# Moving ScalarE's context exponential ahead of the shared-bank copies in each head's slot

## The chip, the cores and the metric

The kernel runs on one core of a Trainium2 chip. The metric is the device time of one execution in microseconds, and the time of a kernel is the median of its runs. The engines are TensorE (PE, with its weight loads shown apart as PEld), VectorE (DVE), ScalarE (ACT), GpSimd (POOL) and SyncE (SP), which here issues most of the DMAs.

## What is computed

32 batches of 256 tokens with 256 channels go through a gated cross-attention block and then through a top-2 mixture of 8 experts. Only the first part matters here:

```python
qkv = (layernorm(x) @ w_qkv.T).reshape(B, N, 3, H, D).transpose(2, 0, 3, 1, 4)   # H = 16 heads of D = 16
k = concatenate([extra_k, k], axis=2)      # 77 context keys beside the 256 of the sequence
v = concatenate([extra_v, v], axis=2)
attn = softmax(einsum('bhnd,bhmd->bhnm', q * scale, k))
out = einsum('bhnm,bhmd->bhnd', attn, v)
x = x + tanh(g_xattn) * (out @ w_proj.T + b_proj)
```

## The kernel before

The attention part is a software pipeline written out by hand. Its unit is a slot: one head of one batch, 16 slots to a batch, 512 heads in all. Every engine has its own `body(b)`, which loops over the 16 slots `h` and asks, by `due(b, h, slot)` and `head_due(b, h, lag)` (lines 71 to 83), which steps of the batches around `b` fall into this slot. Engines meet only through semaphores, and each engine works through its own list strictly in order.

**TensorE** (body at line 929) does in every slot, in this order: `scores` of a head 12 heads ahead (two matmuls into one of two `pair` banks, after the wait on `maxed`); `turned_scores` of the next head (line 837); then, in 12 of the 16 slots, one third of `values` (the product with v, into `o_ps`); and last the one step of `USES` that falls into the slot. These steps all use the one shared PSUM bank `misc`: `row` in slot 0, `neg2` in 1, `v` in 2, `back1` in 3, `x` in 4, `neg3` in 5, `o` in 6, `router` in 7, `q` in 8, `neg0` in 9, `proj` in 10, `k` in 11, `back0` in 12, `neg1` in 13, none in 14, `count` in 15 (the table's slots taken modulo 16). A step waits until the bank is emptied of the step before (`emptied`). The core of `turned_scores` is:

```python
wait(pe, self_exp, g)                 # ACT has done the self exponential of the head before
for k in (0, 1):
    last = mm(self_ps[...], kst[...], qst[...], True, True)
last.then_inc(self_scored, 1)
wait(pe, ctx_exp, g)                  # ACT has done the context exponential of the head before
mm(ctx_ps[0:NC, 0:N], kst[...], qst[...], True, True).then_inc(ctx_scored, 1)
```

There is one `self_ps` bank and one `ctx_ps` bank, so both matmuls of a head wait for the exponentials of the head before, which read those banks.

**ScalarE** (body at line 717) does in slot `h`, in this order: the self exponential of head `h` (line 724, `p<-self_ps`); then what is due: it copies the `misc` bank out (`take`, lines 711 to 715, and the copy of `v` at line 737), copies `o_ps` to `oTs` (line 752, slots 3 and 11, before the steps `back1` and `back0`), takes the router's exponential (line 760), casts expert weights (line 766, slots 7, 8 and 13); and last the context exponential of head `h` (line 771, `p<-ctx_ps`). A `take` waits for `filled`, which TensorE raises at the very end of its slot before.

**VectorE** (body at line 1205) has one row maximum per head (line 1086, which raises `maxed`) and, between them, layer norms, the evacuation of `back0`, `back1` and `proj` (lines 1097 and 1185) and the router's chain of small steps (`route`, line 1103). GpSimd splits values into two halves of float16 and scatters rows; SyncE moves q, k and the maxima through DRAM to turn them. After the 32 batches comes the part of the experts, which the change doesn't touch.

Of the kernel before, what the change touches and what calls it, by code (L numbers as in the profile page):

```python
# [6 lines left out]
ACT = mybir.ActivationFunctionType  # L7
AX = mybir.AxisListType.X

B, N, C, NC = 32, 256, 256, 77  # L10
H, D = 16, 16
# [30 lines left out]
def use(b, name):  # L42

    t = USES[name]
    steps = [-((o - t) // 16) for o in USES.values()]
    if isinstance(b.n, int):
        return sum(max(0, min(B, b.n + k)) for k in steps)
    return b.n * len(USES) + sum(steps)
# [22 lines left out]
def due(b, h, slot):  # L71

    if slot % H != h:
        return None
    n = b.shift(-(slot // H))
    return None if isinstance(n.n, int) and not 0 <= n.n < B else n


def head_due(b, h, lag):

    s = (h - lag) % H
    n = due(b, h, s + lag)
    return n and (n, s)
# [20 lines left out]
def flamingo_block(nc, x, ctx_kT, ctx, g_xattn, g_ffn, wqkvT, wprojT, b_proj, router_w, gate_w, up_w, down_w, out):  # L104
# [7 lines left out]
    with ctx_stack:  # L112
# [3 lines left out]
        def sem(name):  # L116
            return ctx_stack.enter_context(nc.semaphore(name))
# [4 lines left out]
        ctx_ps = ctx_stack.enter_context(nc.psum_tensor("ctx_ps", [128, 512], F32))  # L122
# [119 lines left out]
        with ExitStack() as att_stack:  # L242
            def att(name, shape, dt=F32):
                return att_stack.enter_context(nc.sbuf_tensor(name, shape, dt))
# [3 lines left out]
            p = att("p", [128, 8, 3, N])  # L248
# [55 lines left out]
        self_scored, ctx_scored, self_exp, ctx_exp = sem("self_scored"), sem("ctx_scored"), sem("self_exp"), sem("ctx_exp")  # L304
# [16 lines left out]
        def v_view(par, k0, k1, rows=128):  # L321

            return va[0:rows, par, k0:k1, 0:H * (D + 1)].rearrange("p k (h d) -> p k h d", h=H)
# [4 lines left out]
        class Chain:  # L328
# [16 lines left out]
            def wait(self):  # L345
                self.eng.wait_ge(self.s, self.base + self.n)
# [359 lines left out]
        @block.scalar  # L706
        def _(act):
            act.wait_ge(s_const, 208)
            act.activation(tgx[:], tgx[:], ACT.Tanh).then_inc(s_tanh, 1)
            act.activation(tgf[:], tgf[:], ACT.Tanh).then_inc(s_tanh, 1)  # L710
            def take(b, name, dst, rows=128, cols=512, scale=None):
                act.wait_ge(filled, use(b, name) + 1)
                src = misc[0:rows, 0:cols]
                last = act.copy(dst, src) if scale is None else act.mul(dst, src, scale)
                last.then_inc(emptied, 1)

            def body(b):
                for h in range(H):
                    if bh := head_due(b, h, 0):
                        n, s = bh  # L720
                        g = n.n * H + s
                        act.wait_ge(self_scored, g + 1)
                        wait(act, pv_done, 4 * n.n + s // 4 - 1)
                        act.activation(p[:, s % 8, 0:2].rearrange("p k q -> p (k q)"), self_ps[:], ACT.Exp).then_inc(self_exp, 1)  # L724
                    if n := due(b, h, USES["x"] + 1):
                        wait(act, x_split, n.n)
                        take(n, "x", xT[:])
                    if n := due(b, h, USES["q"] + 1):
                        wait(act, q_split, n.n)
                        take(n, "q", qf[:])  # L730
                    if n := due(b, h, USES["k"] + 1):
                        wait(act, k_split, n.n)
                        take(n, "k", kf[:])
                    if n := due(b, h, USES["v"] + 1):
                        act.wait_ge(filled, use(n, "v") + 1)
                        wait(act, pv_done, 4 * (n.n - 1))
                        act.copy(v_view(n.par, 0, 2)[:, :, :, 0:D], misc[:].rearrange("p (t h d) -> p t h d", t=2, h=H)).then_inc(emptied, 1)
                    for j in range(4):
                        if n := due(b, h, USES[f"neg{j}"] + 1):
                            if j < 2:  # L740
                                wait(act, max_saved[j], 32 * n.n)
                            else:
                                act.wait_ge(max_saved[j % 2], 32 * n.n + 16)
                            take(n, f"neg{j}", negs[:, j % 2], rows=8, cols=128, scale=1.0 / MSCALE)
                    for g, slot in enumerate(OT_SLOT):
                        if n := due(b, h, slot):
                            act.wait_ge(pv_done, 4 * n.n + 2 * g + 2)
                            if g:
                                act.wait_ge(filled, use(n, "back0") + 1)
                            elif not (isinstance(n.n, int) and n.n == 0):  # L750
                                act.wait_ge(filled, use(n.prev(), "back1") + 1)
                            act.copy(oTs[:], o_ps[:]).then_inc(ot_out, 1)
                    if n := due(b, h, USES["o"] + 1):
                        wait(act, o_split, n.n)
                        take(n, "o", oT[:])
                    if n := due(b, h, USES["row"] + 1):
                        take(n, "row", xn2T[:].rearrange("p k t -> p (k t)"))
                    if n := due(b, h, USES["router"] + 2):
                        act.wait_ge(emptied, use(n, "router") + 1)
                        act.activation(ex[:], lg[:], ACT.Exp).then_inc(ex_ready, 1)  # L760
                    for k in range(3):
                        if n := due(b, h, W_HIGH[k]):
                            act.wait_ge(w_scaled, 3 * n.n + k + 1)
                            if k == 0:
                                wait(act, s_wst[n.par], 16 * n.half)
                            act.copy(wout[:, n.par, k], wst[:, n.par, k]).then_inc(w_high, 1)
                    if bh := head_due(b, h, 0):
                        n, s = bh
                        g = n.n * H + s
                        act.wait_ge(ctx_scored, g + 1)  # L770
                        act.activation(p[0:NC, s % 8, 2], ctx_ps[0:NC, 0:N], ACT.Exp).then_inc(ctx_exp, 1)  # L771

            batches(act, body)

            def turned_high(t):
                act.wait_ge(et_filled, t.n + 1)
                act.copy(eTh[:, t.par].rearrange("p k t -> p (k t)"), misc[:]).then_inc(et_hi, 1)

            def high(t, c):
                u = t.n * 8 + c  # L780
                act.wait_ge(mult_done, u + 1)
                act.copy(hh[:, c % 4], h32[:, c % 2]).then_inc(hhi_done, 1)  # L782

            def tile(t):
                first = isinstance(t.n, int) and t.n < 0
                last = isinstance(t.n, int) and t.n == NT
                if first:
                    return turned_high(t.next())
                for c in range(8):
                    if not last:  # L790
                        u = t.n * 8 + c
                        act.wait_ge(gu_filled, u + 1)
                        wait(act, mult_done, u - 1)
                        act.activation(sg[:, c % 2], bank[c % 4 // 2][:, c % 2, 0:TS], ACT.Silu, scale=1.0 / WS).then_inc(silu_done, 1)  # L794
                    if c == 0 and not (isinstance(t.n, int) and t.n == 0):
                        high(t.prev(), 7)
                    if c and not last:
                        high(t, c - 1)
                    if c == 4 and not last:
                        turned_high(t.next())  # L800

            tiles(act, tile)
# [659 lines left out]
```

## Time and profile before

| | |
|---|---|
| median of 3 runs | 2796.71 us (2792.99 to 2799.23) |
| the profiled execution | 2772.68 us, its span 2770.9 us |
| attention part (matmuls of `ctx_ps` for heads) | until about 1516 us of the span |
| busy over the span | PE 90%, PEld 58%, DVE 55%, ACT 39%, POOL 33% |
| mean granted TensorE clock | 0.813 |

The profile gives times of one execution. In a timeline row the columns are the start in us from the span's start, the duration, the engine, the line, the operation, the tile written and the tiles read, and how many instructions are merged; in brackets stands how long the engine was idle just before, and what released it. Nearly all matmuls are recorded at one helper's line (807), so they are told apart by their tiles. A granted clock of 1.00 is 2.4 GHz, 0.50 is 1.2 GHz.

### The profile page before, as it was taken

The page shows a single profiled execution, that of the slowest core. Times are in us where ns is not written, and L with a number is a line of the kernel's source. Part 1 is how long each engine was busy: PE and PEld are TensorE (multiplying, and loading weights), DVE is VectorE, ACT ScalarE, POOL GpSimd, SP SyncE. Part 2 cuts the span into 40 slices and gives each one's busy share as a digit, 9 for nine tenths or more (in the row PEclk, how much of TensorE's full clock was granted, in tenths as well). Part 3 has the DMA queues.
Part 4 walks back from the last instruction along what each step waited for, and adds up shares of the span by engine and source line. Part 5 has one row for each costly group of instructions (what it writes and reads, how often), then busy time and mean ns, then how long its engine had stood idle before and what let it go on. Part 6 is the DMA issues. An engine that isn't in the chain of part 4 may idle for free. (4 is left out here: it accounts for less than half of the span.)

```text
span 2770.9 us, 59840 instructions
## 1 busy us (share of the span) xinstructions
PE 2481.7 (90%) x19217; PEld 1616.8 (58%) x19217; DVE 1515.2 (55%) x4724; ACT 1082.8 (39%) x2748; POOL 917.1 (33%) x870
## 2 busy tenths in 40 slices
PE   3888888888888988888889596999999999999998
PEld 1333333434343433343333475888888888888887
DVE  3354655555455555555554585555555555555555
ACT  1444444444444444444444132333333333333333
POOL 4344454454445444444443102211121121112112
PEclk8676786677667666776675698999999999999999
DMA  3333433333334333433331402424323324242412
GB/s 90 93 106 99 115 108 104 102 111 108 102 102 111 100 109 99 113 102 109 98 111 62 164 17 31 124 33 125 93 63 80 76 32 123 34 121 34 125 31 31
DMA packets 215649, 248.98 MB, mean 90 GB/s; under 512 B 56866, under 2 KB 198947, under 8 KB 215587
## 3 DMA queue, kind: packets, MB, share of 16 engines
q1 hardware_dynamic: 188994, 212.53, 25.9%
q0 software_dynamic: 26592, 35.67, 7.3%
q8 instruction: 34, 0.56, 0.1%
q14 instruction: 29, 0.23, 0.0%
HBM read 326.22 MB, written 101.22 MB: 154 GB/s over the span
## 5 line engine op out<-in xcount | busy, mean ns | idle before, releaser
L807 PE MATMUL pair<-eTh,wb 128*128 128x256 f16 x4544 | 684.0, 273 | 1.5 <-DVE eTl L1313 1.5
L1086 DVE TENSOR_REDUCE negall<-pair 128x2 f32<-128x666 f32 x512 | 425.3, 837 | 172.7 <-PE pair L807 172.5
L794 ACT ACTIVATE sg<-pair 128x256 f32<-128x256 f32 x568 | 217.6, 383 | 714.4 <-PE pair L807 714.4
L1400 DVE TENSOR_TENSOR h<-sg,pair 128x256 f32<-128x256 f32 x568 | 239.0, 421 | 464.3 <-ACT sg L794 463.4
L692 POOL DMA_INDIRECT out<-y,toki x130 | 202.0, 1554 | 837.4 <-DVE y L1323 785.6
L807 PEld LDWEIGHTS pair<-eTh,wb 128*128 128x128 f16 x4544 | 445.9, 99 | 53.1 <-DVE eTl L1313 1.9
L807 PE MATMUL pair<-eTl,wb 128*128 128x256 f16 x2272 | 434.9, 273 | 0.0
L724 ACT ACTIVATE p<-self_ps 128x512 f32<-128x512 f32 x512 | 303.7, 593 | 257.9 <-PE self_ps L807 255.9
L807 PE MATMUL o_ps<-p,va 128*32 128x256 f32 (+1 forms) x3072 | 342.2, 530 | 0.0
L807 PE MATMUL pair<-kst,qst 48*128 48x333 f16 x1024 | 306.6, 393 | 30.3 <-DVE negall L1086 19.5
L807 PE MATMUL ctx_ps<-qst,kst 49*77 49x256 f16 x512 | 184.8, 361 | 122.2 <-ACT p L771 121.9
L807 PE MATMUL self_ps<-qst,kst 49*128 49x256 f16 x1024 | 258.7, 345 | 2.9 <-ACT p L724 1.4
L807 PE MATMUL o_ps<-wb,hh 128*128 128x256 f16 x1120 | 230.3, 273 | 20.5 <-DVE hl L1318 20.5
L807 PEld LDWEIGHTS pair<-eTl,wb 128*128 128x128 f16 x2272 | 222.8, 98 | 26.1
L1318 DVE TENSOR_TENSOR hl<-h,hh 128x256 f16<-128x256 f32 x568 | 236.9, 417 | 0.1
L807 PE MATMUL ctx_ps<-wb,hh 128*128 128x256 f16 x1152 | 235.4, 272 | 1.3 <-ACT hh L782 0.7
L807 PEld LDWEIGHTS ctx_ps<-qst,kst 49*77 49x77 f16 x512 | 67.3, 131 | 284.7 <-ACT p L771 275.9
L782 ACT CAST hh<-h 128x256 f16<-128x256 f32 x568 | 225.3, 397 | 0.2 <-DVE h L1400 0.2
L771 ACT ACTIVATE p<-ctx_ps 77x256 f32<-77x256 f32 x512 | 191.6, 374 | 0.4
L807 PEld LDWEIGHTS pair<-kst,qst 48*128 48x128 f16 x1024 | 61.5, 101 | 175.1 <-issue 120.7
L807 PE MATMUL ctx_ps<-wb,hl 128*128 128x256 f16 x576 | 156.9, 272 | 0.0
L807 PE MATMUL o_ps<-wb,hl 128*128 128x256 f16 x560 | 153.2, 273 | 0.0
(252 smaller groups left out, 3546.3 us busy)
## 6 DMA issues: line engine op xcount, KB each, us to landing
wb<-wsplit SPq DMA_DIRECT2D x73, 3072.0 KB, 12.1
wsplit<-wout SPq DMA_DIRECT2D x32, 768.0 KB, 6.2
xe<-slots SPq DMA_DIRECT2D x72, 260.0 KB, 2.7
kst<-k_turn SPq DMA_DIRECT2D x64, 252.0 KB
qst<-q_turn SPq DMA_DIRECT2D x64, 192.0 KB, 3.4
k_turn<-ks SPq DMA_DIRECT2D x32, 336.0 KB, 2.4
xb<-x SPq DMA_DIRECT2D x32, 256.0 KB
q_turn<-qs SPq DMA_DIRECT2D x32, 256.0 KB, 2.1
```

Source lines behind the costliest of these rows:

```text
L692: pool.indirect_dma_start(out=out[:], out_offset=bass.IndirectOffsetOnAxis(ap=toki[:, t.par, s:s + 1], axis=0), in_=y[:, t.par, s], in_off ...
L724: act.activation(p[:, s % 8, 0:2].rearrange("p k q -> p (k q)"), self_ps[:], ACT.Exp).then_inc(self_exp, 1)
L771: act.activation(p[0:NC, s % 8, 2], ctx_ps[0:NC, 0:N], ACT.Exp).then_inc(ctx_exp, 1)
L782: act.copy(hh[:, c % 4], h32[:, c % 2]).then_inc(hhi_done, 1)
L794: act.activation(sg[:, c % 2], bank[c % 4 // 2][:, c % 2, 0:TS], ACT.Silu, scale=1.0 / WS).then_inc(silu_done, 1)
L807: return pe.matmul(out_, l, r, start=start, stop=stop, **kw)
L1086: dve.tensor_reduce(negall[:, at_:at_ + 2], bank[s % 2][:, :, 0:NK], AX, ALU.max, negate=True).then_inc(maxed, 1)
L1318: dve.tensor_tensor(hl[:, c % 4], h32[:, c % 2], hh[:, c % 4], ALU.subtract).then_inc(hlo_done, 1)
L1400: dve.tensor_tensor(h32[:, c % 2], sg[:, c % 2], bank[c % 4 // 2][:, c % 2, TS:2 * TS], ALU.mult).then_inc(mult_done, 1)
```

## The change

ScalarE's list of a slot is put in another order. The context exponential (with its wait for `ctx_scored`) now stands right behind the self exponential, ahead of all that is due in the slot from the shared bank and beside it. Nothing is added or removed, and no other engine's list changes.

```diff
                         act.activation(p[:, s % 8, 0:2].rearrange("p k q -> p (k q)"), self_ps[:], ACT.Exp).then_inc(self_exp, 1)
+                    if bh := head_due(b, h, 0):
+                        n, s = bh
+                        g = n.n * H + s
+                        act.wait_ge(ctx_scored, g + 1)
+                        act.activation(p[0:NC, s % 8, 2], ctx_ps[0:NC, 0:N], ACT.Exp).then_inc(ctx_exp, 1)
                     if n := due(b, h, USES["x"] + 1):
                         wait(act, x_split, n.n)
                         take(n, "x", xT[:])
...
                             act.copy(wout[:, n.par, k], wst[:, n.par, k]).then_inc(w_high, 1)
-                    if bh := head_due(b, h, 0):
-                        n, s = bh
-                        g = n.n * H + s
-                        act.wait_ge(ctx_scored, g + 1)
-                        act.activation(p[0:NC, s % 8, 2], ctx_ps[0:NC, 0:N], ACT.Exp).then_inc(ctx_exp, 1)
```

## Rows read from the trace of the kernel before

**Rows 1.** The page: busy time of the engines, and the granted clock in 40 slices
```profile
PE 2481.7 (90%) x19217; PEld 1616.8 (58%) x19217; DVE 1515.2 (55%) x4724; ACT 1082.8 (39%) x2748; POOL 917.1 (33%) x870
...
PEclk8676786677667666776675698999999999999999
```

**Rows 2.** Who waited for whom, whole span: us in total, times, longest
```profile
PEld ctx_ps L807 <- ACT p L771: 275.9, 330, 1.5
...
PE ctx_ps L807 <- ACT p L771: 121.9, 243, 1.1
...
DVE xr L1185 <- PE misc L807: 63.1, 32, 7.1
```

**Rows 3.** Timeline, slot 4 (no wait) and slot 5 (with the wait) of one batch
```profile
803.19 0.11 PEld L807 LDWEIGHTS self_ps<-qst,kst 49*128 49x128 f16 x1
...
803.58 0.42 PE L807 MATMUL ctx_ps<-qst,kst 49*77 49x256 f16 x1
...
806.09 0.58 ACT L714 COPY xT<-misc 128x512 f32<-128x512 f32 x1 [1.51 <-PE misc L820]
...
806.57 0.38 ACT L771 ACTIVATE p<-ctx_ps 77x256 f32<-77x256 f32 x1
...
807.01 0.14 PEld L807 LDWEIGHTS ctx_ps<-qst,kst 49*77 49x77 f16 x1 [0.89 <-ACT p L771]
...
807.80 0.14 PEld L807 LDWEIGHTS misc<-ident,negall 128*8 128x8 f32 x1 [0.23 <-DVE negall L1086]
```

**Rows 4.** Timeline of that batch: context weight loads of slots 2, 3, 7, 9, 10, 12
```profile
796.22 0.14 PEld L807 LDWEIGHTS ctx_ps<-qst,kst 49*77 49x77 f16 x1 [0.56 <-ACT p L771]
...
801.77 0.14 PEld L807 LDWEIGHTS ctx_ps<-qst,kst 49*77 49x77 f16 x1 [1.37 <-ACT p L771]
...
813.43 0.14 PEld L807 LDWEIGHTS ctx_ps<-qst,kst 49*77 49x77 f16 x1 [1.41 <-ACT p L771]
...
820.68 0.11 PEld L807 LDWEIGHTS ctx_ps<-qst,kst 49*77 49x77 f16 x1 [1.01 <-ACT p L771]
...
822.37 0.11 PEld L807 LDWEIGHTS ctx_ps<-qst,kst 49*77 49x77 f16 x1 [0.57 <-ACT p L771]
...
828.68 0.11 PEld L807 LDWEIGHTS ctx_ps<-qst,kst 49*77 49x77 f16 x1 [0.91 <-ACT p L771]
```

**Rows 5.** Timeline, slot 11 of that batch (no wait, higher clock)
```profile
825.35 0.10 PEld L807 LDWEIGHTS self_ps<-qst,kst 49*128 49x128 f16 x1
...
825.57 0.27 PE L807 MATMUL ctx_ps<-qst,kst 49*77 49x256 f16 x1
```

**Rows 6.** Timeline, slots 3 and 7: ScalarE's copy and TensorE's next shared-bank step
```profile
800.85 0.59 ACT L752 COPY oTs<-o_ps 128x512 f32<-128x512 f32 x1
...
802.13 0.71 PEld L897 LDWEIGHTS misc<-ident,oTs 128*128 128x128 f32 x4 [0.22 <-issue]
...
812.00 0.58 ACT L714 COPY oT<-misc 128x512 f32<-128x512 f32 x1 [1.80 <-PE misc L820]
...
813.79 1.78 PEld L807 LDWEIGHTS misc<-rout,xn2T 128*128 128x128 f32 x8 [0.22 <-issue]
```

**Rows 7.** Busy time per stretch: us, PE, PEld, DVE, ACT, POOL, clock, DMA share, GB/s
```profile
825.40:836.50 11.10, 8.74 (x86) 4.00 (x85) 10.62 (x35) 6.01 (x14) 5.70 (x6) 0.98 0.23 77
```

**Rows 8.** Timeline of VectorE: `xr` in this batch; `xr`, `rden` in another
```profile
825.44 0.75 DVE L1185 SCALAR_TENSOR_TENSOR xr<-misc,tgx,xr 128x512 f32<-128x512 f32 x1 [0.25 <-PE misc L807]
...
965.99 0.75 DVE L1185 SCALAR_TENSOR_TENSOR xr<-misc,tgx,xr 128x512 f32<-128x512 f32 x1 [3.42 <-PE misc L807]
...
971.87 0.26 DVE L1093 RECIPROCAL rden<-misc 128x16 f32<-128x16 f32 x1 [0.69 <-PE misc L897]
```

**Rows 9.** Busy time per stretch of 2 us (columns as rows 7), at the lower clock
```profile
842.00:844.00 2.00, 2.00 (x14) 0.92 (x14) 0.56 (x1) 0.35 (x1) 0.12 (x1) 0.50 0.58 234
844.00:846.00 2.00, 2.00 (x13) 1.04 (x10) 0.00 (x0) 0.23 (x1) 0.00 (x0) 0.50 0.43 40
```

**Rows 10.** Timeline: the eight matmuls of a third of `values` at either clock
```profile
803.93 1.08 PE L807 MATMUL o_ps<-p,va 128*32 128x256 f32 x8
...
828.91 0.64 PE L807 MATMUL o_ps<-p,va 128*32 128x256 f32 x8
```

## The prediction, made before the changed kernel ran

> **What bounds the kernel now.** I read the page first. TensorE is busy 90% of the span and no other engine over 55%, but in the first half of the span, the attention part, the granted clock is mostly 0.6 to 0.8, and 0.9 in the part of the experts [rows 1]. So TensorE sets the pace, and two things hold it back in attention: waits and its clock. The list of who waited for whom names the wait: the weight load of the context matmul stood idle for ScalarE's context exponential 330 times, 275.9 us in all; after the matmuls' modelled ends 121.9 us of plain idle time are left of it [rows 2]. These two are bounds of the same stall, since an idle weight load costs nothing while the matmuls before it still run.
>
> The timeline shows how it arises. In slot 4 nothing is late: the context matmul starts 0.28 us after the last weight load for the self scores has ended (803.30 to 803.58) [rows 3]. In slot 5 ScalarE has had its self exponential done for long, but it sits before the shared bank's piece `x`, which TensorE fills only at the end of slot 4. The copy runs from 806.09 to 806.67, the context exponential from 806.57 to 806.95, and only then, at 807.01, can TensorE go on [rows 3]. The context scores that this exponential reads were ready a slot earlier. The wait is one of order, not of load: ScalarE is busy 39% [rows 1].
>
> **The change, part by part.** Both positions of the exponential have the same duration, 0.38 us [rows 3], so no work is added. Moved is one instruction and its wait for `ctx_scored`, 512 times. It passes ScalarE's copies and their waits; no DMA is issued from ScalarE, and the queues of SyncE and GpSimd keep their lists.
>
> *What the wait costs in one batch.* The price is the idle time before the weight load, less what a slot without the wait shows from there to the matmul: 0.28 us at the lower clock [rows 3], 0.12 us at the higher (825.45 to 825.57) [rows 5]. Ten of the 16 slots pay it. Slots 1 and 5: 0.89 - 0.28 = 0.61 each (slot 5 is shown) [rows 3]; slots 2 and 6: 0.56 - 0.28 = 0.28 each; slot 3: 1.37 - 0.28 = 1.09; slot 7: 1.41 - 0.28 = 1.13; slot 9: 1.01 - 0.12 = 0.89; slots 10 and 14: 0.57 - 0.12 = 0.45 each; slot 12: 0.91 - 0.12 = 0.79 [rows 4]. The sum is 6.58 us a batch, 211 us over 32 batches, between the two bounds of [rows 2]. This is the most that the order alone can give back.
>
> *What is late next, slots 1 to 7.* Here TensorE's next dependent step is the shared bank's. In slot 5 the copy ends at 806.67 and the next step's weights load at 807.80, 1.13 us later, so 0.61 fits; in slot 7 the copy ends at 812.58 and the router's weights load at 813.79, 1.21 us later, so 1.13 just fits [rows 3, 6]. Slots 1, 2 and 6 have the same form with a full or a shorter copy. Slot 3 doesn't fit: its step `back1` reads `oTs`, whose copy ends at 801.44 whatever the exponential does, and a released weight load follows about 0.06 us after its releaser (806.95 to 807.01) [rows 3, 6]. So `back1` can move from 802.13 to 801.50, 0.63 us of the 1.09. Kept: 0.61 + 0.28 + 0.63 + 0.61 + 0.28 + 1.13 = 3.54 us a batch, 113 us in all.
>
> *What is late next, slots 9 to 14.* Here VectorE takes over. From 825.4 to 836.5 it is busy 10.62 of 11.10 us [rows 7], and the chain starts with the router's exponential, which waits for the copy of `q` as before. In this batch VectorE waits only 0.25 us for the projection at `xr`; in another, whose TensorE ran at the lower clock there, it waits 3.42 us [rows 8]. All 32 waits together are 63.1 us [rows 2], which is about 15 batches of the first kind and 17 of the second (15 x 0.25 + 17 x 3.42 = 62). The first kind gets back 0.25 us of slots 9 and 10. The second kind pays the lower clock's prices, 0.61 + 0.28 = 0.89 us, and gets all of it, and of slot 12 the 0.69 us that VectorE waits at `rden` [rows 8]. Sum: 15 x 0.25 + 17 x (0.89 + 0.69) = 31 us. Bounds for these slots: nothing, if VectorE has no slack at all, and 2.58 us x 32 = 83 us, if its chain moves along. I take 31, near the lower end, since VectorE is 96% busy in that stretch.
>
> *What costs nothing.* The copies now come after the exponential, and could be late by up to 0.38 us if the bank is filled while it runs. TensorE issues the context matmul ahead of `values` and the shared bank's step, so the exponential is normally over before the bank is filled: in slot 5 the copy came after 1.51 us of idle time of ScalarE [rows 3], and 1.80 us in slot 7 [rows 6]. That idle time is the cover. The wait on `ctx_scored` in its new place holds back whatever is due in the slot, but those scores follow the self scores by one matmul of 0.42 us, while the self exponential runs.
>
> **Sum.** 113 + 31 = 144 us off. The profiled execution took 2772.7 us (span 2770.9), so it would come to about 2629. The median of the shown runs is 24 us above it; taking the same difference from the median gives 2796.7 - 144 = **2653 us**.
>
> **The clock.** In slot 2, TensorE was busy in 2.00 of 2.00 us two stretches in a row, and the clock stayed at 0.50, its 1.2 GHz level [rows 9]. So being busy is not enough here to raise it, and the sum leaves it as it was. The Trainium skill's page "TensorE: Matmul & The Clock Gate" (section "What's actually happening") says that the throttled clock is the default and that activity releases it, so a kernel with fewer idle gaps should also run at the higher clock for more of its time. By that rule more would be gained than the sum has; the two stretches agree with it only in part, and it is one of the rivals.
>
> **Rivals.**
> *The clock stays up longer.* With the stall of slot 3 halved, the higher clock that some batches reach there carries through slots 5 and 6. These take 5.91 us together (806.09 to 812.00) [rows 3, 6], 5.02 without the waits; the same matmuls take 1.08 us at one clock and 0.64 at the other, a ratio of 1.69 [rows 10], so 2.05 us a batch, 66 us, more: 2587 us. For it: denser matmuls; against it: the two stretches [rows 9]. Chance 0.18.
> *All batches turn into the second kind.* If the shorter batch shifts the clock's rise behind slots 9 and 10, the 15 batches of the first kind lose 3.42 - 0.25 = 3.17 us each, 48 us: 2701 us. Chance 0.13.
> *The pieces come late.* If in each of the ten slots the copy waits a full exponential and its step has no slack, 320 x 0.38 = 122 us are paid back: 2775 us. The idle times before the copies speak against it. Chance 0.04.
> *Slower.* The clock stays at its lower level in slots 11 to 14 too. TensorE's 8.74 us of work there become 14.8 by the ratio of 1.69, 3.7 us over the 11.10 that VectorE needs [rows 7, 10]; with the 48 us above that is 118 + 48 = 166 us, more than the 144 gained: 2819 us. It decides once more than about six batches in seven lose the clock in all of slots 9 to 14. Against it: the projections before those slots are unchanged and the waits fall. Chance 0.05.
> *No effect.* The order is not what ends the wait (the context scores come late themselves). TensorE issues them a slot before, so hardly: 2797 us. Chance 0.03.
>
> **How the numbers follow.** The forecast has the rest, 0.57; its own range is 2620 to 2690, 113 to 144 us off with some 30 us more where VectorE's chain moves along. The range takes in the clock's two rivals with some margin, 2585 to 2715, and leaves out 0.12. What a measurement of this kernel can tell from no change is about 0.2%, 5.6 us. Faster: 0.57 + 0.18 + 0.13 + 0.04 = 0.92; same 0.03; slower 0.05.
>
> **What would show it.** In the changed profile the row of TensorE waiting for the context exponential should fall from 330 times and 275.9 us to a few tens of microseconds, at most where ScalarE is late after two copies (slots 4 and 8). In slot 3 a weight load of `back1` should wait for `oTs`. VectorE's waits at `xr` should fall below 63.1 us. ScalarE's idle time should stand before its copies rather than before its self exponential. The prediction is wrong if the context wait goes and the slots don't get shorter, above all if the granted clock of the attention part falls in the 40 slices.

## The result: 2427.9 us, 13% faster, two and a half times the forecast gain

The changed kernel's median is 2427.88 us (2411.34 to 2434.92, 4 runs) against 2794.85 us of the kernel before in the same comparison: a ratio of 0.8686, with a 95% interval of 0.8631 to 0.8742. That is 367 us off, where the sum forecast 144 and the range ended at 2585 us. Medians here and below are of all runs of a kernel, ratios leave out the few runs that were clearly slower than the others of the same kernel. The profiled execution took 2434.92 us, its span is 2433.1.

The page of the changed kernel, busy time and granted clock (they answer to [rows 1]):

```profile
PE 2167.5 (89%) x19217; PEld 1540.3 (63%) x19217; DVE 1515.1 (62%) x4724; ACT 1080.3 (44%) x2748; POOL 916.7 (38%) x870
...
PEclk9888889999989998996589899999999999999999
```

The other engines did the same work in the same time (DVE 1515.2 before, ACT 1082.8, POOL 917.1), but TensorE's busy time fell by 314 us with the same 19217 matmuls. An order of instructions can remove waits, it can't make matmuls shorter. The granted clock rose: the digits of the attention part went from mostly 6 and 7 to mostly 8 and 9. In numbers, for the middle of that part (columns as in rows 7; first the kernel before, then the changed one):

```profile
200.00:1300.00 1100.00, 963.40 (x6393) 428.19 (x6391) 597.09 (x1589) 485.07 (x1143) 504.56 (x523) 0.68 0.36 105
```

```profile
200.00:1030.00 830.00, 711.11 (x6401) 364.32 (x6393) 594.54 (x1586) 481.59 (x1142) 504.30 (x522) 0.91 0.50 140
```

Who waited for whom in the changed kernel (us in total, times, longest), to be held against [rows 2]:

```profile
PEld pair L807 <- DVE negall L1086: 85.1, 76, 2.2
...
PEld misc L807 <- DVE xr L1185: 44.9, 30, 1.6
...
PEld ctx_ps L807 <- ACT p L729: 17.5, 114, 0.2
...
DVE xr L1185 <- PE misc L807: 12.4, 4, 3.9
...
PEld self_ps L807 <- DMA qst<-max_turn: 7.4, 8, 2.9
...
PE self_ps L807 <- DMA qst<-max_turn: 5.2, 7, 2.5
```

The wait for the context exponential went from 275.9 to 17.5 us, and its row for the matmuls themselves is gone. What TensorE waits for most now is VectorE. In the kernel before, the first two of these rows were:

```profile
PEld pair L807 <- DVE negall L1086: 52.3, 77, 1.6
...
PEld misc L807 <- DVE xr L1185: 20.9, 30, 1.6
```

The timeline of TensorE's weight loads in one batch: slots 2, 3 (with `back1`), 5, 7 (with the router), 11 and 13, to be held against [rows 3, 4, 6]:

```profile
765.94 0.19 PEld L807 LDWEIGHTS ctx_ps<-qst,kst 49*77 49x77 f16 x1
...
769.12 0.11 PEld L807 LDWEIGHTS ctx_ps<-qst,kst 49*77 49x77 f16 x1
769.54 0.42 PEld L897 LDWEIGHTS misc<-ident,oTs 128*128 128x128 f32 x4 [0.31 <-ACT oTs L757]
...
772.37 0.11 PEld L807 LDWEIGHTS ctx_ps<-qst,kst 49*77 49x77 f16 x1
...
775.27 0.11 PEld L807 LDWEIGHTS ctx_ps<-qst,kst 49*77 49x77 f16 x1
775.88 0.97 PEld L807 LDWEIGHTS misc<-rout,xn2T 128*128 128x128 f32 x8 [0.50 <-ACT oT L714]
...
785.83 0.33 PEld L807 LDWEIGHTS misc<-xTh,wk 128*128 128x128 f16 x4 [1.54 <-DVE xr L1185]
...
791.53 0.10 PEld L807 LDWEIGHTS misc<-ident,negall 128*8 128x8 f32 x2 [1.13 <-DVE o L1097]
```

The context weight loads shown have no wait before them (those of slots 6, 8 and 10 of this batch have 0.15 us), `back1` waits for `oTs` as forecast, and the router waits for the copy of `o`, of which the forecast had said only that it would just fit. From slot 11 on VectorE ends the long waits.

Where the time went is seen by the first score matmuls of slots 1, 9 and the next slot 1. Before:

```profile
792.74 0.46 PE L807 MATMUL pair<-kst,qst 48*128 48x333 f16 x1
...
819.56 0.31 PE L807 MATMUL pair<-kst,qst 48*128 48x333 f16 x1
...
838.13 0.46 PE L807 MATMUL pair<-kst,qst 48*128 48x333 f16 x1
```

After:

```profile
763.58 0.46 PE L807 MATMUL pair<-kst,qst 48*128 48x333 f16 x1
...
779.48 0.31 PE L807 MATMUL pair<-kst,qst 48*128 48x333 f16 x1
...
797.67 0.46 PE L807 MATMUL pair<-kst,qst 48*128 48x333 f16 x1
```

Slots 1 to 8 took 26.82 us and take 15.90; slots 9 to 0 took 18.57 and take 18.19. So the part that VectorE bounds stayed in this batch (0.38 us off, 0.25 forecast for a batch of this kind), and the part that TensorE bounds lost 10.92 us, not 3.54. The 3.54 us of waits leave 23.28; divided by the 1.69 between the two clocks [rows 10] that would be 13.8 us if all eight slots ran at the higher clock. The measured 15.90 lies near that end, as slot 1 still runs at the lower one (its first matmul takes 0.46 us, that of slot 9 takes 0.31).

One batch is not the average. The starts of the score matmuls give the length of every slot; averaged over 23 batches in the middle, slots 1 to 8 went from 25.6 to 16.4 us and slots 9 to 0 from 20.6 to 18.6. (The batch shown before has long slots 1 to 8 and short slots 9 to 0: the lower clock lay on the first and the higher on the second.) So the second part did lose 2.0 us a batch, 64 us in all.

The clock's part is seen alone in slot 8, which paid no wait for the exponential and in which TensorE was busy nearly without a gap in both kernels. It is shown before and after, with 26 recorded matmuls each:

```profile
815.60:819.56 3.96, 3.96 (x26) 2.00 (x26) 1.79 (x4) 0.60 (x1) 0.24 (x1) 0.57 0.34 118
```

```profile
776.87:779.48 2.61, 2.58 (x26) 1.50 (x26) 1.79 (x4) 1.51 (x4) 2.38 (x4) 1.00 0.82 191
```

On the average of the 23 batches slot 8 went from 4.16 us at 0.54 to 2.61 at 1.00. That is 1.55 us a batch, 50 us in all, in a slot from which the order took no wait.

The stretches of 2 us show how the clock holds. Before, the three that follow [rows 9], with slot 3 in the first (columns as in rows 7):

```profile
846.00:848.00 2.00, 1.23 (x11) 0.54 (x7) 0.00 (x0) 1.89 (x5) 0.00 (x0) 0.92 0.02 2
848.00:850.00 2.00, 1.55 (x17) 0.87 (x17) 1.91 (x4) 0.60 (x1) 0.00 (x0) 0.93 0.52 130
850.00:852.00 2.00, 1.72 (x12) 0.55 (x14) 0.96 (x2) 1.34 (x3) 0.60 (x1) 0.50 0.00 0
```

After, slots 3 to 5:

```profile
768.00:770.00 2.00, 1.72 (x13) 0.85 (x10) 0.00 (x0) 1.58 (x4) 0.00 (x0) 1.00 0.68 142
770.00:772.00 2.00, 1.55 (x18) 0.73 (x17) 1.76 (x4) 1.15 (x4) 0.00 (x0) 1.00 0.01 1
772.00:774.00 2.00, 2.00 (x27) 0.91 (x25) 1.20 (x3) 1.50 (x5) 0.73 (x2) 1.00 0.46 131
```

Before, the clock did rise behind the projection `v` of slot 2, then TensorE stood in slot 3 (1.23 of 2.00 us busy), and the clock was back at 0.50 in the third stretch. After, slot 3 is busy for 1.72 of 2.00 us, and the clock stays at 2.4 GHz, though TensorE stands as long as before in the second stretch (1.55 of 2.00 us busy in both). That the stalls are the cause is what the experiments test.

### The profile page after: what moved, and what is told of

Its sections match the earlier page's. It is cut to its first block and busy times, and to the rows that moved or that the text cites. A ratio compares the mean times of both kernels' runs of the same rounds, so it can differ in the third digit from the quotient of the medians.

```text
span 2433.1 us, 59840 instructions
## 1 busy us (share of the span) xinstructions
PE 2167.5 (89%) x19217; PEld 1540.3 (63%) x19217; DVE 1515.1 (62%) x4724; ACT 1080.3 (44%) x2748; POOL 916.7 (38%) x870
## 5 line engine op out<-in xcount | busy, mean ns | idle before, releaser
L724 ACT ACTIVATE p<-self_ps 128x512 f32<-128x512 f32 x512 | 306.8, 599 | 202.8 <-PE self_ps L807 190.5
L807 PE MATMUL pair<-kst,qst 48*128 48x333 f16 x1024 | 255.8, 335 | 63.5 <-DVE negall L1086 55.2
L807 PE MATMUL o_ps<-p,va 128*32 128x256 f32 (+1 forms) x3072 | 278.6, 439 | 0.0
L807 PE MATMUL self_ps<-qst,kst 49*128 49x256 f16 x1024 | 220.4, 300 | 8.7 <-DMA qst<-max_turn 5.2
L807 PE MATMUL ctx_ps<-qst,kst 49*77 49x256 f16 x512 | 155.2, 303 | 0.0
L602 POOL DMA_INDIRECT slots<-row,idx x128 | 132.7, 1037 | 34.2 <-issue 24.3
```

Source lines behind the costliest of these rows:

```text
L602: pool.indirect_dma_start(out=slots[:], out_offset=bass.IndirectOffsetOnAxis(ap=idx[:, b.par, c, t:t + 1], axis=0), in_=row[:, b.par, t], ...
L807: return pe.matmul(out_, l, r, start=start, stop=stop, **kw)
```

## The experiments

Theory A: the stalls had held down TensorE's clock, and what was gained beyond the order's own 144 us is the clock. Theory B: the order alone gives it all, its size was worked out too small, and the clock is a bystander. The ratios are to runs of the kernel before made beside each kernel (medians 2787.5 to 2792.4 us).

**Part of the order: slots 3 and 7 alone, and all but these.** The exponential stands early in the slots of a tuple and late in the others:

```diff
+EARLY = (3, 7)          # in the second kernel all slots but these
...
+                    if h in EARLY and (bh := head_due(b, h, 0)):
...
-                    if bh := head_due(b, h, 0):
+                    if h not in EARLY and (bh := head_due(b, h, 0)):
```

> The new order in slots 3 and 7 alone, where the two longest stalls stood. By the working of the prediction the order gives back 0.63 + 1.13 = 1.76 us a batch there, 56 us. Theory A (what was gained beyond the order's 144 us is TensorE's clock, which the stalls had held down): below 2739 us, between 2560 and 2700, with the granted clock of the attention part clearly up. Theory B (the order alone gives the whole, the working of its size was too small, the clock is a bystander): the two stalls are 2.3 of 6.6 us, so about a third of 367 us, 2670, with any rise of the clock in proportion to the time saved.

> The new order everywhere but in slots 3 and 7. Theory A: the order gives 144 - 56 = 88 us, and the clock rises only in part, since the two longest stalls still break TensorE's work: 2550 to 2700 us. Theory B: two thirds of the gain, about 2550, and every slot outside 3 and 7 as short as in the changed kernel.

Measured: 2638.47 us (ratio 0.9442, 0.941 to 0.9474), 154 us off, with two of ten stalls gone; and 2567.85 us (0.9176, 0.9126 to 0.9226), 225 us off, with the other eight gone. The mean clock of the span rose from 0.813 to 0.870 and 0.885. Both are far more than the order's 56 and 88 us, which speaks against the sizes of the prediction, but each fell near what B expected too. The times alone don't tell the theories apart. The lengths of the slots, averaged as above, do. With slots 3 and 7 alone in the new order, slots 5 and 6 still waited for the exponential as long as before (0.91 and 0.58 us), and yet went from 2.53 to 2.03 and from 2.75 to 2.14 us, as their clock went from 0.67 to 0.99 and 0.97. With all but slots 3 and 7, B wanted every other slot as short as in the changed kernel: slot 8 took 4.04 us at 0.59, not 2.61. Two of its instances:

```profile
785.04:788.85 3.81, 3.69 (x26) 1.97 (x26) 1.79 (x4) 0.87 (x3) 1.99 (x2) 0.67 0.87 244
747.15:751.59 4.44, 4.44 (x26) 2.16 (x26) 1.79 (x4) 0.86 (x2) 0.43 (x1) 0.50 0.62 200
```

Both observations go against B.

**The old order, with TensorE at work in the stalls.** ScalarE's order and with it the waits stay; TensorE does extra matmuls in them (18 a batch), whose results are overwritten.

```diff
+FILL = {1: 3, 2: 1, 3: 5, 5: 3, 6: 1, 7: 5}
...
+            def filler(dst, count):
+                for _ in range(count):
+                    mm(dst, wq[:, 0, 0, 0:128], wq[:, 0, 0, :], True, True)
...
                 last.then_inc(self_scored, 1)
+                if ahead and count:
+                    n, sa = ahead
+                    wait(pe, maxed, n.n * H + sa)
+                    filler(bank[(sa + 1) % 2][:, 0, 0:N], count)
                 wait(pe, ctx_exp, g)
...
-                        turned_scores(*bs)
+                        turned_scores(*bs, head_due(b, h, S_LAG), FILL.get(h, 0))
```

> The old order, and in slots 1, 2, 3, 5, 6, 7 TensorE does 3, 1, 5, 3, 1, 5 extra matmuls (128x128 by 256 columns, float16, constants, into the score bank that is free) while it waits for the context exponential; the order of ScalarE and with it the waits stay. Theory A: the clock rises above 0.85 as a mean and the time falls below 2700 us though nothing is released earlier and TensorE has more to do. Theory B: no faster than before, 2795 to 2830 us, since the extra work lies in the stalls or behind them.

Measured: 2596.82 us, a ratio of 0.9287 (0.9261 to 0.9313), 196 us off. The page's clock of this kernel, and its waits for the context exponential:

```profile
PE 2338.6 (90%) x19784; PEld 1582.8 (61%) x19784; DVE 1512.1 (58%) x4724; ACT 1079.1 (42%) x2748; POOL 917.2 (35%) x870
...
PEclk9879878887988988988757989999999999999999
```

```profile
PEld ctx_ps L808 <- ACT p L772: 175.5, 316, 1.5
```

TensorE did more work (567 more recorded matmuls), still waited 316 times for the exponential, and the kernel was 196 us shorter; its busy time fell by 143 us. This is what A expects and B can't give. The waits are cheaper in total (175.5 against 275.9) since part of each is filled.

**The waits of that kernel without its matmuls.** The edit adds a wait on `maxed` as well, so this is the control:

```diff
-                for _ in range(count):
+                for _ in range(0):
```

> The old order with the waits that the extra matmuls needed, without the matmuls. Theory A: nothing changes, 2785 to 2800 us, so the extra matmuls themselves gave the gain. Rival: the waits shift TensorE against VectorE and this alone gives most of the 195 us that the kernel with the matmuls gained, 2600 to 2650.

Measured: 2775.88 us over ten runs that scatter from 2740 to 2797, a ratio of 0.9909 (0.9874 to 0.9944). The median lies below the range A gave. The waits alone are worth 12 us by the medians and 25 by the ratio, and the matmuls give the rest of the 196, some 171 to 184. From 200 to 1300 us its clock was 0.70 (0.68 in the kernel before), and in the kernel with the matmuls 0.89 from 200 to 1180 us. First the control, then the kernel with the matmuls:

```profile
200.00:1300.00 1100.00, 947.72 (x6380) 426.60 (x6376) 593.80 (x1569) 483.58 (x1139) 504.48 (x522) 0.70 0.37 106
```

```profile
200.00:1180.00 980.00, 862.66 (x7010) 408.26 (x7009) 610.27 (x1642) 494.67 (x1174) 518.70 (x537) 0.89 0.43 122
```

**Slots 1 to 8, and slots 9 to 0.** The same edit as the first, with these slots in the tuple.

> The new order in slots 1 to 8 alone (six of the ten stalls, 4.00 of 6.58 us). Theory A (order plus clock): the order's 113 us, and most of the clock's gain, since slots 9 to 15 ran at the higher clock in many batches already and VectorE sets their length: 2440 to 2540 us. Theory B (the order alone, in proportion to the stalls): 4.00 / 6.58 of 367 us, about 2570.

> The new order in slots 9 to 15 and 0 alone (four stalls, 2.58 of 6.58 us). Theory A: little, the prediction's 31 us where VectorE leaves room, and no new stretches at the higher clock: 2740 to 2775 us. Theory B: 2.58 / 6.58 of 367 us, 144 us, 2650.

Measured: 2453.12 us (0.8826, 0.8762 to 0.8889), 334 us off, in A's range and far from B's 2570: six stalls of ten, 61% of the stalled time, carry 91% of the gain. In that kernel slots 9 to 0, whose order is the old one, also got shorter on the average, from 20.6 to 18.8 us, about as much as in the changed kernel. And 2707.38 us (0.9706, 0.9673 to 0.9739), 80 us off: between the two expectations, so A's 31 us for these slots was too little. Its waits show why:

```profile
DVE xr L1191 <- PE misc L813: 13.2, 4, 5.0
```

VectorE's wait for the projection fell from 63.1 us in 32 batches [rows 2] to 13.2 us in 4. Of the 17 batches that ran slots 9 and 10 at the lower clock, 13 don't any more; they were worth 3.17 us each by [rows 8], some 41 us. For slots 9 and 10 of such a batch the prediction had counted 0.89 us. The two gains, 334 and 80 us, add up to more than 367, since either edit alone raises the clock in slots 9 and 10 (0.78 on the average before; 1.00 and 0.99 with slots 1 to 8 changed, 0.95 and 1.00 with the others).

**A further step: keep the clock up where VectorE bounds.** In the changed kernel the clock still falls in slots 0 and 1, after TensorE has waited for VectorE in slots 11 to 15. Extra matmuls go into slot 14, where the shared bank is free:

```diff
+            def filler(b, count):
+                wait(pe, emptied, use(b, "count"))
+                for _ in range(count):
+                    mm(misc[:, 0:N], wq[:, 0, 0, 0:128], wq[:, 0, 0, :], True, True)
...
+                    if n := due(b, h, USES["count"] - 1):
+                        filler(n, 8)
```

> The new order, and in slot 14, where TensorE waits 0.88 us for a row maximum and the shared bank is free, 8 extra matmuls of 256 columns. Theory A: the lower clock of slots 0 and 1 rises in part, slot 1 gets shorter (2.16 us at the lower clock), 2395 to 2420 us. Theory B: 2428 us or a little above.

Measured: 2413.41 us, 0.8632 (0.8608 to 0.8657). It is what A expected, but its interval overlaps that of the changed kernel. The next kernel adds ten more in slot 11 (into `o_ps`, after a wait on `ot_out`):

> The new order with 8 extra matmuls in slot 14 and 10 in slot 11, where TensorE waits 1.28 us for VectorE (into the bank of the attention's output, once it is copied out). Theory A: the lower clock that had moved to slots 11 and 2 goes as well, mean clock above 0.95 in attention, 2380 to 2405 us. Rival: VectorE sets the length of slots 11 to 15 already, so nothing comes of it, 2405 to 2425.

Measured: 2435.61 us (0.8751, 0.8704 to 0.8798), slower than either expectation, though its clock from 200 to 1020 us was 0.96. So a lower clock isn't what it lost: slot 3 took 3.07 us on the average, against 1.82 in the changed kernel, 40 us in all. Its waits and a timeline of slot 3:

```profile
PE self_ps L807 <- DMA qst<-max_turn: 44.4, 29, 2.5
```

```profile
799.40 0.38 SPq L428 DMA_DIRECT2D wsplit<-wout  x1
799.92 0.49 SPq L462 DMA_DIRECT2D qst<-max_turn  x1
...
805.36 0.39 PE L807 MATMUL self_ps<-qst,kst 49*128 49x256 f16 x2 [0.70 <-DMA qst<-max_turn]
```

Slot 3 now waits for the row maxima, a 2 KB transfer that SyncE issues right behind the 768 KB store of the split weights. The last three kernels put that store four slots later, alone, with the matmuls of slot 14, and with those of slots 11 and 14:

```diff
-                    if n := due(b, h, 16):
+                    if n := due(b, h, 20):
                         store_weights(n)
```

> The new order, and SyncE's store of the split weights (768 KB) four slots later, in slot 4, so that it no longer goes out ahead of the maxima that slot 3 waits for. The kernel with extra matmuls in slots 11 and 14 waited 44 us for those maxima, the changed kernel 5 us. If the wait is one of the queue: a few us at most here, 2415 to 2428 us.

> The later store with 8 extra matmuls in slot 14. That kernel waited 23 us for the maxima, which should go: 2385 to 2405 us. If the maxima land no earlier for the later store, 2413.

> The later store with 8 extra matmuls in slot 14 and 10 in slot 11. That kernel waited 44 us for the maxima: 2375 to 2405 us, against 2436 with the store in its old place. If the clock were the cause of its loss, it stays above 2425.

Measured: 2419.58 us (0.8688, 0.8638 to 0.8738: the same as the changed kernel), **2388.58 us** (0.8548, 0.8518 to 0.8579) and 2405.0 us (0.8594, 0.8554 to 0.8633). The times lie in the ranges expected, the third at the end of its own. The wait for the maxima fell from 23.3 us to 2.7 with the matmuls of slot 14, and from 44.4 us, with those of slots 11 and 14, to

```profile
PE self_ps L807 <- DMA qst<-max_turn: 2.4, 6, 0.9
```

The second beats both kernels of this case: its interval lies clear below that of the changed kernel. The matmuls of slot 11 bring nothing on top. They do shorten slots 9 to 0, from 18.2 to 17.8 us, but slot 8 goes from 3.12 us at a clock of 0.86 to 4.06 at 0.58 and takes more than that back; why the clock falls there is not shown.

## Why the prediction was wrong

*The order's part held.* The wait was one of order, and it went (275.9 to 17.5 us). The next releasers are the copy in slot 3 and VectorE, as named, and the copy in slot 7, which had been said to just fit (7.6 us of idle TensorE in all). From the kernel with filled stalls (2596.82) to the changed one (2427.88) it is 169 us, with clocks that are close (0.89 and 0.91). This bounds the order's part from above, against 144 in the sum, as the step also takes out the 18 extra matmuls a batch and raises the clock a little. No run has the new order at the old clock.

*The step that failed is "The clock".* The prediction put it so: "being busy is not enough here to raise it, and the sum leaves it as it was". That put the clock's part at nothing. The runs put it at some 171 to 184 us (196 with extra matmuls in the old order, less 12 to 25 for their waits), about as much as the order's. The two stretches of [rows 9] were read to an end too early: the clock stood at 0.50 through `v`, rose right behind it, and fell after the stall of slot 3. The next three rows, shown above, had this in them. The rule of the Trainium skill's page "TensorE: Matmul & The Clock Gate" (section "What's actually happening"), that activity releases a clock which is throttled by default, was cited, and the rival that goes its way was given 0.18. The runs agree with it: the clock of 200 to 1300 us was 0.68, that of the kernel with filled stalls from 200 to 1180 us 0.89, that of the changed kernel from 200 to 1030 us 0.91.

*The rival that pointed there was mis-sized.* It let the clock stay up in slots 5 and 6, 2.05 us a batch, 66 us. In the changed batch shown it stays up from the end of slot 2 on, and slots 1 to 8 lost 10.92 us, 7.4 more than the order's 3.54. Slots 3, 4, 7 and 8 had been left out of its price. Nor was a case kept in which the clock rises in both parts, so no rival reached 2428.

*Slots 9 to 14* were put at 31 us, from waits alone; the run with these slots changed gave 80. The batches of the second kind were treated as given. They ran at the lower clock, and all but four turned into the first kind; the rival that had them turn the other way was the wrong one to fear.

*What cost nothing* was nearly right: beyond the 7.6 us in slot 7 late copies don't show, and ScalarE is busy for 1080.3 us as before (1082.8). One sign didn't come: ScalarE still stands longest before its self exponential (190.5 us, 255.9 before), and less before its copies than before (before those of the maxima, `negs`, 42.2 us against 143.6).

## What to carry to other kernels

Where TensorE's granted clock moves during a kernel, ask for two prices of a wait on its path: its own length, and the clock of the work behind it. Here the second came to about as much as the first. It is read from the granted clock right after the stall, in stretches of a few microseconds, and a batch's terms are to be worked out at both clocks. A slot that has no wait of its own, and still changes its length, is the cleanest measure. When a stretch gets shorter, look for the transfer that it used to cover: in the kernels with extra matmuls a 2 KB transfer behind a 768 KB store was the next wait (up to 44.4 us).

## What was not expected of the hardware

Extra work on the busiest engine made the kernel faster: some 570 recorded matmuls into banks that are overwritten took 196 us off the old order (ratio 0.9287), of which the control explains 12 to 25. And busy time didn't tell the clock: TensorE was busy 2.00 of 2.00 us at 0.50 [rows 9], and 1.55 of 2.00 us at 1.00 in the changed kernel (770 to 772 us, above).
